# Down product from high and low halves of float32r, squares' low half on GpSimd, third chunk's keys stacked later

### What does this kernel compute?

```python
def ffn(h):                      # h: layernorm of x, 2048 x 256; up_w 256 x 1024, down_w 1024 x 256
    s = square(relu(h @ up_w)) @ down_w
    y = s + (h @ expert_w) * top2(h @ gate_w).sum(-1)
    return layernorm(y) * gamma + beta
x = x + 0.5 * ffn(layernorm(x))
x = x + attention(layernorm(x))  # causal, 16 heads of 16
x = x + 0.5 * ffn(layernorm(x))
return x
```

### What does the change do?

The down weights are loaded raw and VectorE splits them into a high part (float32r) and a low part, side by side. For the 16 tiles of the four chunks each float32 matmul of 256 columns becomes two float32r matmuls: the high half of the squares against both halves of the weights (512 columns), and the low half of the squares against the high weights (256 columns). VectorE adds the two halves of the result. ScalarE still writes the square, now rounded to float32r; GpSimd squares relu again in float32 and subtracts the rounded square. The relu buffer has four slots in place of two, and each is freed by GpSimd. The second FFN keeps float32 matmuls, with its own copy of the weights, loaded again. The stacking of the third chunk's keys moves behind the fourth chunk's down products.

```diff
+NREL = 4
 def keys_values(c, ...):
-                add(("stack", c))
+                if not hold:
+                    add(("stack", c))
...
     end = NC - 1
+    add(("stack", end - 1))
     values(end - 1, (0, 1))
...
-        wd = at("wd", 28.0625, [P, IC, D], F32)
+        wd = at("wd", 28.0625, [P, IC, 2, D], F32R)
+        raw_d = at("raw_d", 148.0625, [P, IC, D], F32)
+        wd_own = at("wd_own", 44.0625, [P, IC, D], F32)
-        hT = at("hT", 72.0625, [P, IC, CH], F32)
+        hT = [at(f"hT{k}", 72.0625 + 16 * k, [P, IC, CH], F32R) for k in range(2)]
-        relu = at("relu", 104.0625, [P, 2, CH], F32)
+        relu = at("relu", 104.0625, [P, NREL, CH], F32)
...
 # SyncE
+                    sp.wait_ge(wd_lo, 1)
-                    for c in range(NC - 1):
+                    for c in range(OT):
                         ones_rows(c)
...
                 elif kind == "stack":
+                    if c >= OT:
+                        sp.wait_ge(y_done, NT)
+                        ones_rows(c)
...
 # GpSimd
+                if kind == "up":
+                    c, i = what
+                    u = IC * c + i
+                    gp.wait_ge(hid_done, u + 1)
+                    sq = relu[:, u % NREL]
+                    nc.gpsimd.tensor_tensor(sq, sq, sq, ALU.mult).then_inc(hid_squared, 1)
+                    if c and i == 0:
+                        gp.wait_ge(y_done, TC * c)
+                    gp.wait_ge(hid_squared, u + 1)
+                    nc.gpsimd.tensor_tensor(hT[1][:, i], sq, hT[0][:, i].bitcast(F32), ALU.subtract).then_inc(hid_low, 1)
...
 # ScalarE
-                    if u >= 2:
-                        act.wait_ge(hid_done, u - 1)
-                    nc.scalar.activation(relu[:, u % 2], ...)
+                    if u >= NREL:
+                        act.wait_ge(hid_low, u - NREL + 1)
+                    nc.scalar.activation(relu[:, u % NREL], ...)
...
 # VectorE
                     if c == 0 and i == 5:
+                        v_.wait_ge(wd_loaded, 16)
+                        nc.vector.tensor_copy(wd[:, :, 0], raw_d[:]).then_inc(wd_hi, 1)
+                        v_.wait_ge(wd_hi, 1)
+                        nc.vector.tensor_tensor(wd[:, :, 1], raw_d[:], wd[:, :, 0].bitcast(F32), ALU.subtract).then_inc(wd_lo, 1)
...
-                    nc.vector.tensor_tensor(y[:, k], ps[:, bank_of(event), 0:D], moe[:, k], ALU.add).then_inc(y_summed, 1)
+                    if v < NT:
+                        nc.vector.tensor_tensor(y[:, k], ps[:, bank_of(event), D:2 * D], moe[:, k], ALU.add).then_inc(y_half, 1)
+                        v_.wait_ge(y_half, v + 1)
+                    rest_of_y = y if v < NT else moe
+                    nc.vector.tensor_tensor(y[:, k], ps[:, bank_of(event), 0:D], rest_of_y[:, k], ALU.add).then_inc(y_summed, 1)
...
 # TensorE
-                        elif c < NC and j == 0:
+                        if j == 0:
                             pe.wait_ge(hid_done, IC * c + i + 1)
-                        mm = nc.tensor.matmul(ps[:, bank_of(ring), 0:D], hid[:, i, P * j:P * j + P], wd[:, i, :],
-                                              start=(i == 0), stop=(i == IC - 1))
+                            pe.wait_ge(hid_low, IC * c + i + 1)
+                        nc.tensor.matmul(ps[:, bank_of(ring), :], hT[0][:, i, P * j:P * j + P], wd[:, i].rearrange("p a d -> p (a d)"),
+                                         start=(i == 0), stop=(i == IC - 1), skip_group_check=True)
+                        mm = nc.tensor.matmul(dst, hT[1][:, i, P * j:P * j + P], wd[:, i, 0], start=False, stop=(i == IC - 1),
+                                              skip_group_check=True)
```

More of the change, by code:

```diff
@@ L402, in build @@
         raw_w = at("raw_w", 158.1875, [P, 3, KC, D], F32)
-        hT_own = [at(f"hT_own{t}", 36.0625 + 4 * t, [P, IC, P], F32) for t in range(OT)]
+        hT_own = [at(f"hT_own{t}", 118.0625 + 4 * t, [P, IC, P], F32) for t in range(OT)]
         relu_own = at("relu_own", 136.0625, [P, 2, CH], F32)
@@ L439, in build @@
         turned, xT_hi, xT_lo = (sem(n) for n in ("turned", "xT_hi", "xT_lo"))
-        up_done, relu_done, hid_done = (sem(n) for n in ("up_done", "relu_done", "hid_done"))
+        up_done, relu_done, hid_done, hid_squared, hid_low = (
+            sem(n) for n in ("up_done", "relu_done", "hid_done", "hid_squared", "hid_low"))
+        y_half = sem("y_half")
+        wd_hi, wd_lo, wd_own_loaded = sem("wd_hi"), sem("wd_lo"), sem("wd_own_loaded")
         moe_done, y_done, route_ready, moe_scaled, y_summed = (
@@ L474, in chunk_of @@
             return (v // TC, v % TC) if v < NT else (NC + v - NT, 0)
-        def hidden(c):
-            return hT_own[c - NC] if c >= NC else hT
         def diagonal(e):
@@ L545, in _ @@
             sp.dma_start(raw_g[:, :, D:YW], gate_w.rearrange("(c p) n -> p c n", p=P)).then_inc(wg_loaded, 16)
-            sp.dma_start(wd[:], down_w.rearrange("(c p) n -> p c n", p=P)).then_inc(wd_loaded, 16)
+            sp.dma_start(raw_d[:], down_w.rearrange("(c p) n -> p c n", p=P)).then_inc(wd_loaded, 16)
             load_rows(1)
@@ L580, in _ @@
                             sp.wait_ge(w_lo, SPLIT_FFN + 3)
-                        if c == 3:
-                            sp.wait_ge(y_done, NT)
-                            ones_rows(c)
                     sp.wait_ge(part_l, KC * c + w + 1)
@@ L608, in _ @@
                     sp.wait_ge(turned, TURN[event] + 1)
+                    sp.dma_start(wd_own[:], down_w.rearrange("(c p) n -> p c n", p=P)).then_inc(wd_own_loaded, 16)
                     sp.dma_start(wo[:], woT.rearrange("(c p) n -> p c n", p=P)).then_inc(wo_loaded, 16)
@@ L646, in _ @@
                 kind, *what = event
-                if kind == "moe":
+                if kind == "up":
[8 more added lines that the diff above has]
+                    nc.gpsimd.tensor_tensor(hT[1][:, i], sq, hT[0][:, i].bitcast(F32), ALU.subtract).then_inc(hid_low, 1)
+                elif kind == "moe":
                     beta(what[0])
@@ L685, in square @@
                     act.wait_ge(y_done, TC * c)
-                nc.scalar.activation(hidden(c)[:, u % IC], relu[:, u % 2], ACT.Square).then_inc(hid_done, 1)
+                nc.scalar.activation(hT[0][:, u % IC], relu[:, u % NREL], ACT.Square).then_inc(hid_done, 1)
             def root(ln, n):
@@ L727, in _ @@
                     act.wait_ge(up_done, u + 1)
-                    if u >= 2:
-                        act.wait_ge(hid_done, u - 1)
-                    nc.scalar.activation(relu[:, u % 2], ps[:, bank_of(event), :], ACT.Relu).then_inc(relu_done, 1)
+                    if u >= NREL:
+                        act.wait_ge(hid_low, u - NREL + 1)
+                    nc.scalar.activation(relu[:, u % NREL], ps[:, bank_of(event), :], ACT.Relu).then_inc(relu_done, 1)
                     if i:
@@ L752, in _ @@
                     act.wait_ge(hid_turned, 2 * t + half + 1)
+                    if t == 0 and half == 0:
+                        act.wait_ge(v_done, NT)
                     nc.scalar.activation(hT_own[t][:, half * G:(half + 1) * G], ps[:, bank_of(event), :].rearrange("p (i n) -> p i n", i=G),
@@ L791, in _ @@
                     if e == 0:
-                        act.wait_ge(hid_done, IC * NC)
+                        act.wait_ge(hid_low, IC * NC)
                     if e >= NPR:
@@ L1083, in _ @@
                         bank_free(ring)
-                    hid = hidden(c)
                     for i in range(IC // 2) if kind == "down0" else range(IC // 2, IC):
-                        if c >= NC and i % G == 0:
-                            pe.wait_ge(hT_own_done, 2 * (c - NC) + i // G + 1)
-                        elif c < NC and j == 0:
-                            pe.wait_ge(hid_done, IC * c + i + 1)
-                        if v == 0 and i == 0:
-                            pe.wait_ge(wd_loaded, 16)
-                        mm = nc.tensor.matmul(ps[:, bank_of(ring), 0:D], hid[:, i, P * j:P * j + P], wd[:, i, :],
-                                              start=(i == 0), stop=(i == IC - 1))
+                        dst = ps[:, bank_of(ring), 0:D]
+                        if c >= NC:
+                            if i % G == 0:
+                                pe.wait_ge(hT_own_done, 2 * (c - NC) + i // G + 1)
+                            if v == NT and i == 0:
+                                pe.wait_ge(wd_own_loaded, 16)
+                            mm = nc.tensor.matmul(dst, hT_own[c - NC][:, i, :], wd_own[:, i, :], start=(i == 0), stop=(i == IC - 1))
+                            continue
+                        if v == 0 and i == 0:
+                            pe.wait_ge(wd_hi, 1)
+                            pe.wait_ge(wd_lo, 1)
+                        if j == 0:
+                            pe.wait_ge(hid_done, IC * c + i + 1)
+                            pe.wait_ge(hid_low, IC * c + i + 1)
[3 more added lines that the diff above has]
```

(1 more changed line is left out.)

### Where does the old version spend its time?

One profiled execution on the slowest core, in us unless ns is written; L12 is line 12 of the kernel. 1 busy time (PEld: TensorE's weight loads), 2 busy tenths in 40 slices (PEclk: granted clock), 3 DMA queues, 4 the chain that ended last, 5 costly groups with the idle time before them and its releaser, 6 DMA issues.

```text
span 290.0 us, 5784 instructions; the slowest of 8 cores (285.5 to 290.0 us)
## 1 busy us (share of the span) xinstructions
PE 262.7 (91%) x2260; PEld 197.2 (68%) x2260; DVE 170.7 (59%) x450; ACT 135.9 (47%) x289; POOL 35.5 (12%) x81
## 2 busy tenths in 40 slices
PE   7299999999999999999899959988879989999793
PEld 7178898789986788866688846744435545556582
DVE  4516666547577588876567872399997740000323
ACT  2438324962326742246531254632426468777431
POOL 4003000025000070001152110300010120000000
PEclk9869999999999999999999998999999999999999
DMA  6982000399912038400058604484000000000001
GB/s 98 295 217 81 1 0 0 106 191 215 172 18 70 5 108 142 75 2 1 1 159 143 109 0 111 111 138 83 2 0 2 3 2 2 2 2 2 0 3 36
DMA packets 14155, 19.65 MB, mean 68 GB/s; under 512 B 2928, under 2 KB 12912, under 8 KB 13744
## 3 DMA queue, kind: packets, MB, share of 16 engines
q1 hardware_dynamic: 14128, 19.28, 30.9%
HBM read 13.38 MB, written 3.80 MB: 59 GB/s over the span
## 4 chain that ended last, share of the span: by engine, by line
PE 74%; DVE 18%; DMA 3%; ACT 2%; issue 2%; SPq 1%; DVEq 0%; ACTq 0%
PE ps L1031 29%; PE ps L1092 22%; PE ps L1206 8%; DVE mxp L973 6%; PE ps L1191 5%; DVE ps L877 4%; DMA raw_u<-in_up_w 3%; PE ps L1023 2%; PE ps L1187 2%; PE ps L1150 2%; DVE xn L864 1%; PE ps L1162 1%; DVE Q L985 1%; PE ps L1227 1%; DVE xT L872 1%
## 5 line engine op out<-in xcount | busy, mean ns | idle before, releaser
L796 ACT ACTIVATE pr<-ps 128x512 f32<-128x512 f32 (+3 forms) x96 | 46.9, 494 | 35.7 <-PE ps L1191 33.6
L1092 PE MATMUL ps<-wd,hT 128*128 128x256 f32 x256 | 59.1, 380 | 0.0
L1031 PE MATMUL ps<-xT,wall 128*128 128x512 f32 x192 | 52.9, 427 | 5.3 <-DVE xT L872 4.7
L1092 PEld LDWEIGHTS ps<-wd,hT 128*128 128x128 f32 x256 | 47.5, 190 | 5.9
L1031 PEld LDWEIGHTS ps<-xT,wall 128*128 128x128 f32 x192 | 37.8, 199 | 13.9 <-issue 4.9
L877 DVE CUSTOM_DVE_ANT_0 ps<-ps,mask 128x512 f32<-128x512 f32 (+1 forms) x48 | 41.3, 880 | 2.1 <-PE ps L1162 2.0
L1206 PE MATMUL ps<-pr,V 128*17 128x128 f32 (+6 forms) x768 | 34.8, 256 | 1.2 <-ACT sums L803 1.1
L1191 PE MATMUL ps<-Q,K 128*128 128x128 bf16 (+6 forms) x384 | 33.5, 209 | 1.1 <-DVE Q L985 1.1
L1191 PEld LDWEIGHTS ps<-Q,K 128*128 128x128 bf16 x384 | 22.2, 100 | 9.6 <-issue 2.3
L730 ACT ACTIVATE relu<-ps 128x512 f32<-128x512 f32 x32 | 19.1, 598 | 18.2 <-PE ps L1031 18.1
L758 ACT ACTIVATE sd<-mv,eps_t 128x1 f32<-128x1 f32 x18 | 5.3, 295 | 43.2 <-DVE mv L930 43.2
(11 more groups left out here) (101 smaller groups left out, 324.8 us busy)
## 6 DMA issues: line engine op xcount, KB each, us to landing
k_parts_d<-parts SPq DMA_DIRECT2D x8, 384.0 KB, 3.8
K<-k_parts_d SPq DMA_DIRECT2D x4, 768.0 KB, 9.1
K<-ones SPq DMA_DIRECT2D x4, 512.0 KB, 6.6
K<-k_parts_d SPq DMA_DIRECT2D x4, 512.0 KB, 11.3
raw_u<-in_up_w SPq DMA_DIRECT2D x2, 512.0 KB, 8.4
wd<-in_down_w SPq DMA_DIRECT2D x1, 1024.0 KB, 10.1
x<-in_x SPq DMA_DIRECT2D x2, 512.0 KB, 7.7
K<-k_parts_d SPq DMA_DIRECT2D x4, 256.0 KB, 12.6
```

Of the source, the lines that this page charges most:

```text
L796: nc.scalar.activation(pr[:, e % NPR, :, q0:P], ps[:, bank_of(event), :].rearrange("p (j q) -> p j q", j=G)[:, :, q0:P], ACT.Exp, scale=SC ...
L1031: mm = nc.tensor.matmul(dst, lhs(a, k), rhs(b, k), start=(n == 0), stop=(n == 3 * len(chunks) - 1))
L1092: mm = nc.tensor.matmul(ps[:, bank_of(ring), 0:D], hid[:, i, P * j:P * j + P], wd[:, i, :], start=(i == 0), stop=(i == IC - 1))
```

### How fast was the old version?

| quantity | value |
|---|---|
| median of 3 runs | 291.4 us |
| profiled execution, its own time | 292.02 us |
| its span, slowest core (core 2) | 290.0 us |
| spans of all cores | 285.5 to 290.0 us |
| granted TensorE clock by core | 0.979 to 0.991 |
| busy: PE, DVE, ACT, POOL | 262.7, 170.7, 135.9, 35.5 us |
| chain that ended last | PE 74%, DVE 18%, DMA 3% |
| of it, line 1031 (float32r products) and line 1092 (down) | 29% and 22% |
| chunks of the first FFN, start of their first up product | 14.14, 45.73, 83.3, 123.6 us |

### What did the forecast say?

TensorE was taken to set the pace in the first two chunks, with VectorE nearly full in the third and fourth. First chunk +6, second -2, keys +5, later chunks +2 gave +11 us, about 302 us, range 294 to 309 us.

### Faster or slower?

New time over old: 1.102, so slower.

The change made the kernel slower: the ratio of its time to that of before is 1.102, with a 95% interval of 1.098 to 1.107, so about 321 us against 291.3 us. The forecast was 302 us with a range of 294 to 309 us: the right direction, but about a third of the loss. The profiled execution took 322.70 us and spans 320.6 us on core 4.

A forecast was written before the change was run, and what follows sets the result against it.

The forecast's parts named there:

- The tile on TensorE: First two chunks, down tile: float32r matmuls take 2.8 us in place of 3.45 us, 0.65 us less a tile.
- GpSimd's time per up product: Every up product: GpSimd's new square and subtraction take about 2.4 us, against 1.39 us on TensorE, 19 us a chunk.
- the contention term: Third and fourth chunks: slower VectorE copies while GpSimd is busy, counted with the second add as +2 us together.
- the wrong wait: First chunk: the first down tile waits for GpSimd's low half until near 40 us, 8 us lost, +6 with shorter tiles.
- The keys' wait: Before the first scores: key parts queue behind GpSimd's squares, the stack lands near 95 us, TensorE arrives near 90: +5 us.
- The gain of the shorter tiles: Down tiles: 2 us gained in each of the first two chunks, nothing in the third and fourth, where VectorE is nearly full.
- The other outcome that the prediction named: GpSimd needs only about 1.6 us a product, first chunk stalls 2 us, keys in time: 287 us; chance of faster 0.11.

### Why the direction was right and the size wrong

The forecast was 302 us, 11 us slower; measured was a ratio of 1.102 to 291.3 us, 30 us slower. The main cause is GpSimd's work beside VectorE: two operations of 128x512 on GpSimd for each up product, 80 us in all, beside which VectorE's scalings from SBUF to SBUF run about three times as long (four normalised rows 4.49 us in place of 1.38 us). With this work left out, the rest of the change kept, the kernel took 291.3 us, the time of before. With the same work done on a buffer that nothing reads, it took 308 to 310 us, against 291.4 us without it: about 17 of the 30 us are contention, with no wait for a result of GpSimd: slower operations on VectorE, and TensorE's low clock in the gaps that they make. The other 13 us went when the key parts, the relu slots and the products no longer waited for GpSimd's queue.

**The tile on TensorE was right.** It was forecast to shrink by 0.65 us; in the first chunk a tile takes 3.98 us in place of 4.63 us.

**GpSimd's time per up product was nearly right.** The forecast was 2.4 us; undisturbed the pair takes 2.34 us (starts at 38.85 and 41.19 us). In the first chunk, however, three products took 4 us more in all, as VectorE was splitting the weights and scaling constants just then, so the low half ended at 43.6 us and not at 40.

**The step that failed is the contention term.** The prediction put "slower copies while GpSimd is busy" into a remainder of 2 us for the third and fourth chunks, together with the second add, and gave it nothing in the first two chunks. The trace before already showed the effect: VectorE's four normalised rows took 1.38 us at 30.2 us, with GpSimd idle, and 2.66 us at 105.4 us, where GpSimd added beta. After the change the six sets of such rows from the first to the fourth chunk take 4.49, 4.47, 4.16, 4.59, 3.08 and 4.09 us. These rows lie on the path, as every transpose and product of a chunk starts from them. In the third and fourth chunks alone (from the first score product to the attention) the time grew by 12.4 us (101.9 against 89.5 us), where 2 were forecast. Behind the waits for the rows at 110.6 and 156.0 us TensorE's clock was low again, 0.51 for 2.9 us after the first: six matmuls of 512 columns took 2.52 and 2.56 us in place of 1.39 us, so at least 2 of these 12.4 us are the clock.

**The first chunk was explained by the wrong wait.** The forecast was that TensorE waits for the low half, 8 us, less shorter tiles: +6. The second chunk started 11.7 us later (57.38 against 45.73 us). Yet with the low half computed and not waited for, the ratio stayed at 1.102: VectorE's constants and rows end within 1 us of GpSimd's low half (44.5 and 43.6 us), and either of them alone holds the chunk. Taking one of two nearly equal waits away gives next to nothing. The low clock behind the gap (0.50 for 3 us) added to it; that was not in the sum.

**The keys' wait was right in kind, and its size was near by luck.** The forecast was that the key parts end at 79 us instead of 66 us, that the stack lands at 95 us and that TensorE is there at 90 us: 5 us. They ended at 84.8 us, the stack was there at 103.0 us and TensorE at 97.0 us. Both came 6 to 8 us later than forecast, as the first two chunks took longer than forecast, and the difference stayed: TensorE stood still for 6.1 us, and with the key parts on VectorE the kernel took 6 us less (ratio 1.083), 7 us less where the low half wasn't read either. What the forecast left out is the clock: after the gap TensorE ran at a granted clock of 0.54 for 6 us, and twice six matmuls of 512 columns took 2.56 and 2.35 us in place of 1.39 us, another 2 us.

**The gain of the shorter tiles was covered by other waits.** The prediction let it count in the first two chunks, 2 us in each. From the second chunk's first up product to the standstill ahead of the scores TensorE took 39.6 us, against 39.2 us before: no gain. Even without GpSimd's work the time shows none (ratio 0.999, 0.997 to 1.002). There the weights' split on VectorE (1.2 and 2.7 us) stands ahead of the second chunk's rows, the first score product waits 1.45 us for the keys' stack, which is issued 1.2 us later than before, and in the third chunk VectorE sets the tile at 4.68 us, where TensorE alone would need 0.65 us less than the 5.07 us of before. The other outcome that the prediction named, 287 us with a quick GpSimd, was therefore out of reach.

**Put together**, by runs that each give back one thing more: not waiting for the low half 0 us, key parts off GpSimd 7 us, relu slots and beta off its queue 6 us (from 314.9 to about 309 us; the two were not measured apart), the work itself 17 us. In another order the shares could differ. The split of these 17 us into slower rows of VectorE and TensorE's low clock in the gaps that follow was not measured apart.

The Trainium skill, page "SBUF — State Buffer", section "Who interferes with whom", says that VectorE's second pair of SBUF ports is shared with GpSimd. By that section a `tensor_scalar` in a two-port mode takes the pair for its whole instruction, or waits for the whole of GpSimd's if that came first, and a VectorE operation with two inputs in SBUF contends with a GpSimd operation that reads SBUF. The traces agree: `xn` (a `tensor_scalar`) goes from 0.345 us to about 1.1 us, near the length of one GpSimd operation (1.04 to 1.27 us), the sum that reads one input from PSUM does not change (0.42 us), and GpSimd's own operation is stretched from 1.04 to 3.09 us beside VectorE's subtraction of 128x2048. Which mode `xn` ran in no trace here shows.

### What carries over to other kernels?

Work given to an idle GpSimd is not free for VectorE: before moving it, list VectorE's scalings and its operations with two inputs in SBUF in that stretch, and price each at about the length of a GpSimd operation (here 1.1 us for a row of 0.345 us), above all those that a chunk's first product waits for. Look in the trace before for one place where the two already overlap, and scale it to the new load rather than leave it as a remainder. Where two engines end at nearly the same moment, removing either wait gives next to nothing, so an experiment that takes the work away says more than one that takes the wait away.

### What did the runs show of the hardware?

- Small operations are hit hardest: a scaling of 20 columns on VectorE took 0.226 us before and 0.917 us, in the mean, beside GpSimd's operations; the eight `ahead` operations (19, 20 and 128 columns) grew from 1.25 to 6.91 us.
- VectorE's statistics were not slowed: four on a chunk's rows took 1.39 us beside GpSimd's work (at 37.63 us) and 1.40 us before.
- A subtraction of 128x512 takes 0.69 us on VectorE, 1.0 us in the mean there beside GpSimd's operations, and 1.15 to 1.27 us on an undisturbed GpSimd.
- TensorE's clock fell behind standstills of other engines' making: 0.50 for 3 us after the gap up to 103.0 us and 0.51 for 2.9 us after the wait up to 115.9 us, with six float32r matmuls of 512 columns at 2.52 to 2.56 us in place of 1.39 us.
